# A ring of four gathered units in place of eight, and a third buffer of widened lane one-hots in the space

## What was changed

The ring has four units in place of eight, and SyncE frees the unit two before the one that landed. The segment's slot in the ring follows RU by itself. Behind the smaller ring, in the part that the buffers of the linear layer (`xnT4`, `ybuf`) share, lies the third buffer of widened one-hots; ScalarE waits for the stores of `ybuf` before it first writes it, and from then on may be two quads of segments ahead of TensorE's oldest.

```diff
-RU = 8
-BACK = 4
+RU = 4
+OB = 3
+BACK = 2
...
         rows_flat = take(RU * HALVES * W)
         rows = rows_flat.rearrange("p (r h w) -> p r h w", h=HALVES, w=W)
+        third = arena[:, room[0]:room[0] + QUAD * HALVES * P]
+        room[0] = max(room[0], (4 + YB) * D)
...
+        onehot.append(third.rearrange("p (k h m) -> p k h m", h=HALVES, m=P))
...
                 act.wait_ge(s_oh16, q + 1)
-                if q >= 2:
-                    act.wait_ge(s_agg, QUAD * (q - 1))
-                act.activation(onehot[q % 2].rearrange("p k h m -> p (k h) m"), onehot16[q % 2], ACT.Copy).then_inc(s_oh, 1)
+                if q == OB - 1:
+                    for b in range(3):
+                        act.wait_ge(s_yst[b], 16 * (5 if b == 0 else 4))
+                if q >= OB:
+                    act.wait_ge(s_agg, QUAD * (q - OB + 1))
+                act.activation(onehot[q % OB].rearrange("p k h m -> p (k h) m"), onehot16[q % 2], ACT.Copy).then_inc(s_oh, 1)
...
-                        mm = pe.matmul(bank[bank_of(n)][:, 0:W], onehot[n // QUAD % 2][:, n % QUAD, h, :], pair[:, h * W:(h + 1) * W],
+                        mm = pe.matmul(bank[bank_of(n)][:, 0:W], onehot[n // QUAD % OB][:, n % QUAD, h, :], pair[:, h * W:(h + 1) * W],
                                        start=(h == 0), stop=(h == HALVES - 1))
```

## What the kernel has to compute

```python
xn = layernorm(x)
agg = segment_sum(xn[dst_of_edge_index_1], src_row, N)   # 100,000 gathered rows, added by segment
cnt = segment_sum(ones, ...)
x = x + xn @ W1.T + b1 + (agg / max(cnt, 1)) @ W2.T + b2
g = layernorm(x)                                         # 8 experts, 2 chosen per node
x = x + sum over chosen e of prob_e * (relu(g @ W1[e].T + b1[e]) @ W2[e].T + b2[e])
```

## The kernel as it stood

| what | value |
|---|---|
| median (lowest to highest) of 3 runs | 2025.65 us (2017.76 to 2025.71) |
| profiled execution's own time | 2024.7 us |
| its span | 2022.9 us |
| mean granted TensorE clock, share of full | 0.958 |
| gathers of rows (L591) run from | 119.8 to 1195.8 us |
| segment matmuls (L1195) run from | 127.1 to 1222.6 us |
| GpSimd busy, 400 to 600 us | 157.66 us (140 gathers) |
| TensorE busy, 400 to 600 us | 173.06 us |

### One profiled run, no edit

How to read it: one execution, slowest core, us unless ns; L and a number is a source line. 1 busy time by engine, 2 the same in 40 slices (tenths; PEclk the granted TensorE clock), 3 DMA queues, 4 the chain that set the end, 5 groups by cost and what they waited for, 6 DMA issues and landing times.

```text
span 2022.9 us, 40397 instructions
## 1 busy us (share of the span) xinstructions
PE 1783.0 (88%) x10822; PEld 1514.0 (75%) x10822; DVE 1017.7 (50%) x2245; ACT 890.1 (44%) x2557; POOL 1229.4 (61%) x1146
## 2 busy tenths in 40 slices
PE   5888998799777888777787889999999999999997
PEld 3755775577545666656666778999999999999997
DVE  6879887988567866644444576511111111111111
ACT  5831761277211465411221586644444444444443
POOL 2057777788777777777777743444444444544443
PEclk9989999999898989989998888999999999999999
DMA  6133333333333333333333667734334334242421
GB/s 190 63 92 100 94 98 97 99 88 87 97 97 102 94 92 91 96 102 100 102 99 100 187 188 253 231 90 123 72 87 123 67 92 104 54 124 36 122 36 17
DMA packets 104624, 211.55 MB, mean 105 GB/s; under 512 B 26710, under 2 KB 69884, under 8 KB 98614
## 3 DMA queue, kind: packets, MB, share of 16 engines
q0 software_dynamic: 61376, 129.59, 26.0%
q1 hardware_dynamic: 29664, 67.66, 9.9%
q10 hardware_dynamic: 13462, 12.84, 1.9%
HBM read 361.34 MB, written 35.04 MB: 196 GB/s over the span
## 4 chain that ended last, share of the span: by engine, by line
PE 46%; POOL 32%; issue 11%; DVE 4%; DMA 3%; ACT 2%; SPq 1%; DVEq 0%; ACTq 0%; POOLq 0%
POOL arena L591 32%; PE bank L1230 19%; PE bank L1246 18%; PE bank L1195 3%; DMA arena<-ytab,arena 2%; PE bank L1024 2%; PE bank L1218 1%; PE bank L970 1%; SPq L431 1%; DMA arena<-in_dst 1%; ACT arena L670 1%; DVE agg L1847 0%; DMA agg<-xtab_a,arena 0%; DVE arena L1385 0%; DVE arena L1394 0%
## 5 line engine op out<-in xcount | busy, mean ns | idle before, releaser
L591 POOL DMA_INDIRECT arena<-ytab,arena x784 | 832.4, 1062 | 245.0 <-issue 231.9
L1195 PE MATMUL bank<-arena 128*128 x2356 | 659.1, 416 | 171.6 <-SPq L479 154.9
L1195 PEld LDWEIGHTS bank<-arena 128*128 128x128 f32 x2356 | 448.8, 205 | 283.3 <-issue 227.7
L863 ACT ACTIVATE arena<-bank,agg 128x128 f32<-128x128 f32 x848 | 310.9, 367 | 411.1 <-PE bank L1230 353.5
L1230 PEld LDWEIGHTS bank<-arena,agg 128*128 128x128 f32 x3392 | 397.5, 193 | 5.3 <-ACT arena L863 0.2
L1230 PE MATMUL bank<-arena,agg 128*128 128x128 f32 x3392 | 399.3, 276 | 0.0
L1847 DVE TENSOR_TENSOR agg<-agg,bank 128x257 f32 x589 | 247.4, 420 | 289.6 <-PE bank L1195 257.0
L1246 PE MATMUL bank<-agg,arena 128*128 128x256 f32 x1696 | 383.7, 379 | 0.2 <-DMA agg<-in_b 0.2
L729 ACT ACTIVATE arena<-arena 128x1024 f32<-128x1024 f16 x148 | 156.3, 1056 | 503.2 <-DVE arena L1557 495.1
L624 POOL DMA_INDIRECT out<-arena x106 | 172.8, 1630 | 327.9 <-issue 241.2
L1246 PEld LDWEIGHTS bank<-agg,arena 128*128 128x128 f32 x1696 | 314.0, 190 | 38.8 <-DMA agg<-in_b 0.5
(11 more groups left out here) (268 smaller groups left out, 1518.2 us busy)
## 6 DMA issues: line engine op xcount, KB each, us to landing
agg<-in_w SPq DMA_DIRECT2D x212, 1024.0 KB
agg<-in_b SPq DMA_DIRECT2D x106, 128.0 KB
arena<-ytab,arena POOLq DMA_INDIRECT x784
ytab<-arena SPq DMA_DIRECT2D x12, 512.0 KB, 2.9
node<-in_x SPq DMA_DIRECT2D x6, 896.0 KB, 12.5
out<-node ACTq DMA_DIRECT2D x6, 896.0 KB
xtab<-xn ACTq DMA_DIRECT2D x35, 128.0 KB, 4.0
xtab_a<-xn ACTq DMA_DIRECT2D x14, 128.0 KB, 3.7
```

Of the source, the lines that this page charges most:

```text
L591: pool.indirect_dma_start(out=rows[:, v % RU, h, 0:D], out_offset=None, in_=ytab[:, :], in_offset=bass.IndirectOffsetOnAxis(ap=rowidx[g % ...
L863: act.activation(hT[:, m, :], hidden_bank(j, m)[:, 0:T], ACT.Relu, bias=b1b[:, b, m:m + 1]).then_inc(s_fr, 1)
L1195: mm = pe.matmul(bank[bank_of(n)][:, 0:W], onehot[n // QUAD % 2][:, n % QUAD, h, :], pair[:, h * W:(h + 1) * W], start=(h == 0), stop=(h = ...
```

## A guess before measuring

The prediction took GpSimd's issuing of gathers to bound the stage, from about 2027 us for the unchanged time. Adding 12 (release), 11 and 14 (TensorE's lag), less 2 (buffer), gave 35 us more: 2060 us forecast, range 2034 to 2105.

## Timing with the edit

Run time went up by 2.7%.

The kernel with the change takes 2073.1 us (median of 9 runs, 2066.4 to 2080.4). The kernel before, run beside it, takes 2017.9 us (10 runs, 2013.1 to 2025.7). The ratio is 1.0274, 95% interval 1.0252 to 1.0297: 55 us slower.

The account below looks back on a forecast made before the run.

Parts of the forecast that it names:

- the sum: Whole kernel: 12 us for SyncE's release, 11 and 14 us for TensorE's lag, less 2 us for the buffer: 35 us.
- GpSimd's issue of gathers bounds the stage, and waiting adds to the end: Between 120 and 1196 us: issuing 784 gathers takes 1064 of 1076 us; any holdup of GpSimd delays the end one for one.
- The third one-hot buffer: ScalarE's widened one-hots: removes next to nothing, since its 8.0 us of waiting for a buffer is off the path; credited 2 us.
- SyncE's release: Freeing ring places: just in time, about 0.7 us before GpSimd asks; table loads cost 0.5 us each, 24 loads, 12 us.
- A second part I had put at nothing: Landing of unit v-2 in the ring: about 0.7 us before GpSimd asks, just in time, with no cost of its own.
- TensorE's lag: Ring of four allows under two units of lag, eight about six: 11 us in the first group, 14 us in later ones.
- the bursts: Later groups: TensorE works in bursts beside sort, table making and gates; 12 to 15 at about one us, 14 us.
- The strongest way to be wrong: Gather stage: TensorE rarely two units behind, landings always in time, so about 2027 us; chance of the same time 0.10.

## Review

### Why the prediction was right, and which of its terms were mis-sized

**What it said and what came.** I forecast 2060 us, 2034 to 2105, slower with a chance of 0.86. Measured were 2073.1 us, slower by 55 us where the sum said 35. Against 2025.65 us, the median known then, the measured time stands 47 us higher; the kernel before measured 2017.9 us over ten runs.

**GpSimd's issue of gathers bounds the stage, and waiting adds to the end: held, but not one for one.** Its waits for a free place in the ring grew from 12.3 to 100.2 us, the gathers lasted 65 us longer, and the last sum came 51 us later. What I left out is the end: with eight places the last gather started 28 us ahead of the last sum, and with four 14 us, so 13 us of its delay cost nothing. The count of what moved: waits beyond the usual gap rose from 5.7 to 77.1 us, 6 us less of busy time and 13 us at the end come off, and 51 us are left, close to the 50 us between the profiled executions.

**The third one-hot buffer was credited with 2 us: nothing measurable.** With it taken out alone the changed kernel took 2070.8 us, against 2073.1 us, within the spread of either. ScalarE had been waiting for VectorE's one-hots (495.1 us) and hardly ever for a buffer (8.0 us).

**SyncE's release, sized at 12 us: this is the term that failed, and the main cause.** GpSimd lost most of its time because SyncE frees a place later than before relative to the landings. The mechanism was right: with four places, two back, unit v can be gathered only after v-2 has landed, about 0.7 us before GpSimd asks, and a load of SyncE's table of sixteen entries in between uses that up. The size was wrong. I put the excess at 0.5 us for each of 24 loads, and no row showed such a load. In the changed kernel there are 26, and the waits behind 25 of them hold 39.5 us. In the first and third group a load takes 1.2 to 1.4 us from a landing passed on to the release behind it, and its wait is 0.4 us on average, near my guess; in the second and fourth it takes 3.5 to 3.9 us, and its wait is 2.5 us (35.6 us over 14). In the ring of eight, with the release moved as late as that and nothing else changed, the kernel took 2065.0 us, 45 of the 55 us; with the release one landing earlier than that, 2022.5 us, 5 us over the kernel before. In the ring of four, moving the release one unit earlier took the time from 2073.1 to 2041.0 us. Reading the table four entries at a time, with the release where the change had put it, gave 2053.7 us, so that the length of the loads accounts for about 19 of the 55 us. A second part I had put at nothing: I took the landing to be always just in time, and by itself it came too late for 13.2 us of waits away from loads in the changed kernel, and for 18.6 us in the ring of eight with the late release.

The release had only about 0.7 us to spare because a landing takes its time: in the trace a unit is in a median of 1.8 us after its second gather ends, 2.8 us after that gather starts. The Trainium skill, DMA: Bandwidth & Descriptors, Anatomy of one DMA — SWDGE (gpsimd) path, gives about 2.0 us of fixed cost plus the bytes over 436 GB/s, an estimated 2.3 us for 128 KB; the measured times, by the end and by the start of the gather, lie on both sides of that.

**TensorE's lag, sized at 11 + 14 us: about right in size, but it is the lesser part.** With the release early enough that loads hardly show, the ring of four was 21 us slower than before and the ring of eight 5 us: 16 us for the room, 21 us at most. The trace of the changed kernel tells it apart from the late landings: TensorE was last for 9.8 us of waits in the first group, sized at 11, and for 14.4 us in the later ones, sized at 14. The second size is in part luck: no row had shown the bursts. And I had held that TensorE's lag stays under four units behind the first group, from a view that ended at 1130 us; in the kernel before SyncE waited 43.5 us for TensorE, 16 times, behind that point, so the lag was four units and more at the end of the fourth group. The two parts also overlap: 45 us for the late release alone and 21 us for the small ring with an earlier one are 66, and the change costs 55.

**The strongest way to be wrong** was that TensorE is seldom two units behind and the landing always in time. TensorE held up 22 of 388 units, for 24.2 us; the landing, with the load behind it, held up 48 more, for 52.7 us. Neither half held, the second by more.

**In one sentence:** the time went to GpSimd waiting for a place that SyncE had not yet freed, mainly because the release now follows the landing of the unit two before and not four before (45 us by itself, of 55), and in the lesser part because TensorE's lag counts in the smaller ring.

### What to carry to other kernels

A ring has two numbers: how far the consumer may fall behind, and how far ahead of the producer's request the release is given. Shrinking a ring shrinks both. Where one engine passes landings on and releases places in the same loop, count its longest step (here the register load of 16 entries, every 16 units, up to 3.9 us) against the second number; an engine that is never busy in the profile can be the one that stops the bottleneck. In a ring of four, freeing one unit earlier gave back 32 of 55 us without any memory.

### What the runs showed of the hardware

- Reading table entries into SyncE's registers takes long, and how long depends on the buffer that is read: in the changed kernel 1.2 to 1.4 us for sixteen entries from one, 3.5 to 3.9 us from the other (0.5 and 1.1 us for four, in the run with short loads). Meanwhile SyncE passes on neither a landing nor a release. The page's busy shares show nothing of it, and what makes the second buffer slower was not tried.
- A unit's landing came a median of 1.8 us after its second gather ended, and over 2.5 us after it in 43 of 392 units with the change (39 before).
- TensorE's granted clock, a share of 2.4 GHz averaged over the span, was 0.946 with the change and 0.958 before, with 0.951 for the late release in the ring of eight and 0.960 for both kernels with the release one unit earlier than that. Segment matmuls took 424 ns in place of 416 ns, 16.6 us more in all. Longer idle stretches of TensorE go with it (its wait for landed units rose from 154.9 to 196.5 us); whether the lower clock adds to the lag was not tried.
